# Cross attention's scores on four row tiles instead of two, with banks and orders laid out anew

### What does this kernel compute?

```python
x = layernorm(x + favor_attention(x))
q = rope(heads(x @ Wq.T + bq)); k = rope(heads(ctx @ Wk.T + bk)); v = heads(ctx @ Wv.T + bv)
scores = einsum('bhqd,bhkd->bhqk', q, k) * 16 ** -0.5      # 256 queries x 77 keys, 16 heads
out = einsum('bhqk,bhkd->bhqd', softmax(scores), v)
x = layernorm(x + merge(out) @ Wo.T + bo)
x = layernorm(x + moe_ffn(x))
```

### What does the change do?

Each 32 contraction rows (two heads) become a row tile of their own: `ktbd` holds two heads' keys per row, 2 x 77 = 154 columns, and a query tile's scores are eight calls on four row tiles, each row tile into its own bank. Heads of the cross attention's queries and keys are permuted on the host, so that a unit's heads are the same consecutive eight as before. VectorE's units keep their size, but two units become ready at once. All PSUM banks are handed out anew, and the order of the pieces in a step is changed on every engine. Among the moves on TensorE: the second query tile's scores, `probs_T` of groups 0 and 1 and `weigh_values` of unit 0 come in the following step instead of the same; VectorE keeps the maxima and differences of all four units in the same step, but takes both maxima of the first tile ahead of its differences and subtracts those of the second tile near the step's end; ScalarE's copy `kvT` and the first exponent of a sample move to the start of its following step.

```diff
+def cross_head_at(c, j):
+    return 4 * (j // 2) + 2 * c + j % 2
...
-        pairs = [pb(f"psum_{2 * n}{2 * n + 1}", 1024) for n in range(4)]
-        bank = lambda n: pairs[n // 2][:, 512 * (n % 2):512 * (n % 2 + 1)]
-        k_bank, q_bank, v_bank, n_bank, kv_bank = bank(3), bank(7), bank(1), bank(1), bank(4)
-        f_banks, ft_banks = (pairs[1], pairs[3], pairs[1], pairs[0]), (pairs[3], pairs[0])
-        num_banks, oT_bank, wo_bank, x1T_bank = (bank(7), bank(4)), bank(2), bank(6), bank(0)
-        xq_bank, qT_bank, s_banks = bank(4), bank(6), (pairs[3], pairs[1], pairs[1], pairs[3])
-        p_banks, o_banks = (bank(4), bank(5), bank(0), bank(6), bank(7)), (bank(5), bank(1))
+        psum = pb("psum", 8 * 512)
+        bank = lambda n: psum[:, 512 * n:512 * (n + 1)]
+        pair = lambda n: psum[:, 512 * n:512 * (n + 2)]
+        k_bank, q_bank, v_bank, n_bank, kv_bank = bank(6), bank(7), bank(2), bank(2), bank(2)
+        f_banks, ft_banks = (pair(0), pair(5), pair(3), pair(0)), (pair(4), pair(4))
+        num_banks, oT_bank, wo_bank, x1T_bank = (bank(2), bank(4)), bank(3), bank(3), bank(7)
+        xq_bank, qT_bank, s_banks = bank(6), bank(5), (pair(6), pair(4), pair(4), pair(0))
+        p_banks, o_banks = (bank(2), bank(6), bank(5), bank(2), bank(7)), (bank(4), bank(1))
...
-        ktbd = sb("ktbd", [P, DC, 4, LK])
+        ktbd = sb("ktbd", [P, DC, 2, LK])
...
-            def scores(b, u):
-                t, c = u // 2, u % 2
-                if u == 0:
+            def scores(b, t):
+                if t == 0:
                     after(pe, qT_out, 1, b, 1)
                     after(pe, ktbd_s, 1, b, 1)
-                for s in range(2):
-                    last = mm(s_banks[u][:, 512 * s:512 * s + 4 * LK], qT[64 * s:64 * s + 64, c, t * P:(t + 1) * P],
-                              ktbd[64 * s:64 * s + 64, c, :, :])
+                for c in range(DC):
+                    for r in range(4):
+                        rows, o = slice(32 * r, 32 * r + 32), 512 * (r % 2) + 2 * LK * c
+                        last = mm(s_banks[2 * t + r // 2][:, o:o + 2 * LK], qT[rows, c, t * P:(t + 1) * P], ktbd[rows, c, :, :])
                 last.then_inc(s_mm, 1)
...
             def s_maximum(b, u):
-                after(dve, s_mm, 4, b, u + 1)
+                after(dve, s_mm, 2, b, u // 2 + 1)
```

More of the change, by code:

```diff
@@ L287, in decoder_layer @@
                  "qc": qc[:], "qs": qs[:], "qr": qr[:], "x2c": flat(x2c, "t d")}
-        D_ = stage_d(nc, sb, spare, sem, g, x2_dram, out, (pairs[0], bank(4), pairs[1], bank(5), bank(6), bank(7)), ones, minus_half, cst, rows,
+        D_ = stage_d(nc, sb, spare, sem, g, x2_dram, out, (pair(0), bank(4), pair(2), bank(5), bank(6), bank(7)), ones, minus_half, cst, rows,
                      x2_stored, out_stored, zeroed, y1_sum, y3_sum, ft_out, y3_dram, y3_stored,
-                     (bank(2), bank(6), bank(6), bank(2), bank(6)), bank(1))
+                     (bank(3), bank(7), bank(0), bank(6), bank(4)), bank(2))
         block = ctx.enter_context(nc.Block())
@@ L420, in norms_T @@
                     pe.wait_ge(L["cst"], 16)
-                after(pe, k_out, 2, b, 2)
-                after(pe, q_out, 2, b, 2)
+                after(pe, k_out, 2, b, 1)
+                after(pe, q_out, 2, b, 1)
                 for c in range(DC):
@@ L569, in step @@
                 if A:
+                    kq_proj(a, 0, k_bank, w["ak"], k_mm)
+                if Cc:
+                    if Bb:
+                        after(pe, ft_out, 2, b, 1)
+                        after(pe, f_sub, 4, b, 4)
+                    if not Bb:
+                        after(pe, s_sub, 4, c, 2)
+                        after(pe, y2_sum, 1, c - 1, 1)
+                    scores(c, 1)
+                if second:
+                    after(pe, ft_out, 2, b, 1)
+                    pre_keys(3)
@@ new lines, in step @@
+                if A:
+                    if Bb:
+                        after(pe, kv_out, 2, b, 2)
+                    kq_proj(a, 1, q_bank, w["aq"], q_mm)
+                if Cc:
+                    if not third:
+                        after(pe, stz_s, TT, c - 1, TT)
+                    probs_T(c, 0)
+                    if A:
+                        after(pe, k_out, 2, a, 2)
+                    probs_T(c, 1)
+                if Bb:
+                    if Cc:
+                        after(pe, s_sub, 4, c, 3)
+                    if not Cc:
+                        pe.wait_ge(pre_dve, 10)
+                    features_T(b, 1)
+                    if Cc:
+                        after(pe, pt_out, GROUPS, c, 1)
+                    numerators(b, 0)
+                    numerators(b, 1)
@@ L570, in step @@
+                if A:
+                    if Cc:
+                        after(pe, s_sub, 4, c, 4)
                     if second:
                         pe.wait_ge(pre_dve, 8)
-                    if third:
-                        after(pe, s_sub, 4, c, 3)
[L574 to L585, removed]
@@ L586, in step @@
-                if Cc:
+                    features(a, 0)
+                    if Bb:
+                        after(pe, o_a, 2, b, 1)
+                    norms_T(a)
+                if Cc:
+                    if not Bb:
+                        after(pe, s_sub, 4, c, 3)
                     probs_T(c, 2)
@@ L589, in step @@
                     pre_values(0)
[L590 to L602, removed]
                 if Bb:
@@ L607, in step @@
                     transpose_rows(oT_bank, oa).then_inc(oaT_mm, 1)
+                if A:
+                    norms(a)
                 if Cc:
-                    weigh_values(c, 1)
+                    weigh_values(c, 0)
                 if Bb:
[L611 to L614, removed]
                     after(pe, oaT_out, 1, b, 1)
@@ L619, in step @@
                 if Cc:
-                    if not Bb:
-                        pe.wait_ge(D_.ix, D_.same_ready)
+                    if A:
+                        after(pe, n_out, 1, a, 1)
+                    probs_T(c, 3)
+                if second:
+                    after(pe, n_out, 1, a, 1)
+                    pre_values(1)
+                if Cc:
+                    if A:
+                        after(pe, q_out, 2, a, 2)
+                    probs_T(c, 4)
+                if second:
+                    after(pe, q_out, 2, a, 2)
+                    pre_values(2)
+                if Cc:
+                    weigh_values(c, 1)
+                if A:
+                    if second:
+                        pe.wait_ge(pre_act, 1)
+                    features(a, 1)
+                if Cc:
+                    if A:
+                        after(pe, f_sub, 4, a, 1)
+                    if not A:
+                        after(pe, s_sub, 4, c, 4)
                     weigh_values(c, 2)
                 if second:
+                    after(pe, f_sub, 4, a, 1)
                     pre_values(3)
@@ L627, in step @@
                 if A:
[L628 to L631, removed]
+                    if Bb:
+                        after(pe, y1_sum, 1, b, 1)
+                    if Cc:
+                        after(pe, o_b, 2, c, 1)
+                    features(a, 2)
                 if not A and not Bb:
@@ L665, in step @@
                 if second:
+                    pe.wait_ge(pre_dve, 12)
                     pre_centered()
                 if Bb:
-                    if not Cc:
-                        pe.wait_ge(pre_dve, 12)
+                    if A:
+                        after(pe, f_sub, 4, a, 2)
                     after(pe, x1T_out, 1, b, 1)
@@ L674, in step @@
                 if A:
-                    after(pe, n_out, 1, a, 1)
+                    if not Bb:
+                        after(pe, n_out, 1, a, 1)
+                    if second:
+                        pe.wait_ge(pre_act, 2)
                     values(a)
@@ L679, in step @@
                 if A:
-                    after(pe, f_sub, 4, a, 1)
-                    features(a, 2)
+                    if Cc:
+                        after(pe, y2_sum, 1, c, 1)
+                    if not Bb:
+                        after(pe, f_sub, 4, a, 1)
+                    if second:
+                        pe.wait_ge(pre_dve, 13)
+                        pe.wait_ge(pre_act, 4)
+                    features(a, 3)
                 if not A and not Bb:
-                    pe.wait_ge(D_.p_act, 1)
+                    after(pe, y2_sum, 1, c, 1)
                     D_.prep_constants(pe)
-                if A:
-                    after(pe, v_out, 1, a, 1)
-                    features(a, 3)
                 if Bb:
[L689 to L692, removed]
                     queries_T(b)
                 if Cc:
-                    after(pe, y2_sum, 1, c, 1)
+                    if A:
+                        after(pe, f_sub, 4, a, 3)
+                    if not A and Bb:
+                        after(pe, y1_sum, 1, b, 1)
```

(189 more changed lines are left out.)

112 lines of the change are left out of this document (26 added, 86 removed).

### Where does the old version spend its time?

The page is one execution under the profiler, slowest core; times in us unless marked ns, Lnnn a source line. Parts: engine busy times, 40 slices in busy tenths (PEclk is TensorE's granted clock), DMA queues, the critical chain, the costliest instruction groups (busy, mean ns, idle before and its releaser), DMA issues.

```text
span 441.6 us, 8130 instructions
## 1 busy us (share of the span) xinstructions
PE 400.9 (91%) x2636; PEld 312.2 (71%) x2636; DVE 313.8 (71%) x709; ACT 177.4 (40%) x278; POOL 111.3 (25%) x169
## 2 busy tenths in 40 slices
PE   4799998999999999999999999999987985999970
PEld 3578666977887797789779778977864843645650
DVE  2852487479679967977896798789778833467783
ACT  1623245545635653462565356347413421221210
POOL 3023410103311130322023031302311436142225
PEclk9999998999999999999999999999998996899985
DMA  8900010002011201201020120100010103311000
GB/s 284 363 31 26 7 48 2 1 7 73 2 49 17 66 24 28 74 0 48 6 71 24 27 75 0 48 7 24 24 30 26 50 30 100 79 32 45 24 1 25
DMA packets 26192, 20.95 MB, mean 47 GB/s; under 512 B 13297, under 2 KB 22009, under 8 KB 26042
## 3 DMA queue, kind: packets, MB, share of 16 engines
q1 hardware_dynamic: 24872, 17.83, 13.5%
q0 software_dynamic: 576, 1.31, 1.2%
q10 hardware_dynamic: 722, 1.53, 1.0%
HBM read 13.48 MB, written 6.82 MB: 46 GB/s over the span
## 4 chain that ended last, share of the span: by engine, by line
PE 74%; DVE 10%; issue 8%; ACT 4%; DMA 2%; POOL 1%; DVEq 0%; SPq 0%; ACTq 0%; POOLq 0%
PE psum L368 51%; PE psum L1641 6%; PE psum L548 4%; PE psum L494 3%; DVE smax L969 3%; PE psum L1667 2%; PE psum L480 2%; ACT qk L773 1%; PE psum L507 1%; ACT phi L788 1%; DVE pr L1794 1%; DMA weights<-in_w_aq 1%; DMA pr<-x_rows,src_row 1%; PE psum L1479 1%; POOL out L1612 1%
## 5 line engine op out<-in xcount | busy, mean ns | idle before, releaser
L788 ACT ACTIVATE phi<-phi 128x1024 f32<-128x1024 f32 x32 | 33.8, 1055 | 32.3 <-DVE phi L960 32.3
L940 DVE TENSOR_REDUCE fmax<-psum 128x16 f32<-128x1024 f32 x32 | 38.9, 1215 | 9.4 <-PE psum L368 9.4
L368 PEld LDWEIGHTS psum<-vbd,prT 128*128 128x128 f32 x320 | 38.3, 191 | 3.7 <-issue 2.1
L1231 POOL TENSOR_SCALAR rs<-mv 128x2 f32<-128x2 f32 x24 | 4.6, 192 | 139.1 <-issue 95.8
L960 DVE TENSOR_TENSOR phi<-psum,shift 128x1024 f32<-128x1024 f32 x32 | 39.1, 1221 | 0.8
L368 PE MATMUL psum<-vbd,prT 128*128 128x68 f32 (+1 forms) x320 | 39.4, 275 | 0.0
L368 PE MATMUL psum<-xT,weights 128*128 128x256 f32 x128 | 32.4, 400 | 5.6 <-DMA weights<-in_w_aq 5.6
L368 PE MATMUL psum<-projbd,qk 64*128 64x256 f32 x256 | 34.4, 396 | 1.3 <-ACT qk L773 0.8
L1641 PE MATMUL psum<-sq,w 128*128 128x512 f32 x64 | 31.6, 639 | 0.7 <-ACT sq L1689 0.7
L368 PEld LDWEIGHTS psum<-xT,weights 128*128 128x128 f32 x128 | 25.1, 201 | 9.1 <-DMA weights<-in_w_aq 5.6
L773 ACT ACTIVATE prT<-psum 128x512 f32<-128x512 f32 x40 | 23.0, 601 | 21.3 <-PE psum L548 21.1
(11 more groups left out here) (187 smaller groups left out, 796.7 us busy)
## 6 DMA issues: line engine op xcount, KB each, us to landing
xT<-in_xT SPq DMA_DIRECT2D x8, 256.0 KB, 2.6
xrow<-in_x SPq DMA_DIRECT2D x8, 256.0 KB, 2.8
w<-in_w_units SPq DMA_DIRECT2D x8, 256.0 KB, 2.7
x_rows<-x SPq DMA_DIRECT2D x8, 256.0 KB, 2.3
y_rows<-y SPq DMA_DIRECT2D x8, 256.0 KB, 2.1
out<-x SPq DMA_DIRECT2D x8, 256.0 KB, 2.1
w_units<-in_w_units SPq DMA_DIRECT2D x1, 1024.0 KB
cst<-in_cst ACTq DMA_DIRECT2D x1, 845.0 KB, 7.1
```

The lines of the kernel that those rows point to most:

```text
L368: return nc.tensor.matmul(o, l, r, start=start, stop=stop)
L788: nc.scalar.activation(f, f, ACT.Exp).then_inc(f_exp, 1)
L940: nc.vector.tensor_reduce(fmax[:, u, :], f_banks[u][:].rearrange("p (h m) -> p h m", m=M), AX_X, ALU.max).then_inc(f_max, 1)
```

### How fast was the old version?

| what | value |
|---|---|
| time, median of 3 runs (lowest to highest) | 442.33 us (441.94 to 444.6) |
| the profiled execution's own time / its span | 443.47 us / 441.6 us |
| mean granted TensorE clock | 0.967 of full |
| PE busy | 400.9 us, 91% of the span |
| PEld (weight loads, overlapping PE) | 312.2 us, 71% |
| DVE busy | 313.8 us, 71% |
| ACT busy | 177.4 us, 40% |
| POOL busy | 111.3 us, 25% |
| PE in the chain that ended last | 74% |
| DVE in the chain that ended last | 10% |

### Faster or slower?

Change in run time: +0.85%.

The kernel after takes 446.84 us (median of 7 runs, 444.72 to 448.57), the kernel before 442.65 us in the runs beside it; the ratio is 1.0085, 95% interval 1.0061 to 1.011. It is slower by 0.9%, 4.2 us. The forecast was 436.5 us. All times in this document are medians of the runs with a mean granted TensorE clock of 0.95 or more, which leaves out one run of the row tiles alone (660.91 us at 0.58), one of the last experiment (601.82 us at 0.64) and three of the kernel before.

A forecast was written before the change was run, and what follows sets the result against it. TensorE was taken to bound the kernel where the change acts: 442.3 us less 7.8 for faster scores, plus 2 for waits and drain, gave 436.5 us. The range was 428.5 to 446 us with 8 in 10.

The forecast's parts named there:

- four row tiles run side by side and halve the scores' time on TensorE: Scores on TensorE: half as many columns pass one after the other, saving 1.3 us a sample, 7.8 us over six samples.
- the new orders and banks cost 2 us: Losses set against the gain: 1 us for waits in the steps and 1 us for the last sample's drain.
- a microsecond taken from TensorE in a steady step is a microsecond of the end: Steady steps: TensorE, busy 49.54 us of 50, sets the time; its order matters only where it creates or removes waits.
- the banks cost about 1 us in all: Steady steps: scores fill four banks at once, a subtraction frees two after 0.80 us; waits 0.1 to 0.2 us a step.
- the drain grows by 1 us: Last sample: second tile's scores, all transposes and first weighing move into the next step, where TensorE already idles; 1 us allowed.
- The way to slower that was named: Scores: four tiles' loads and passes do not overlap, plus 3 us of waits, about 451 us; slower by over 1%: 0.18.

The follow-up runs named there:

- the last experiment: Kernel after, with the second score unit's difference ahead of the gate and the last sample's drain ordered as in the kernel before: 441.7 us, ratio 0.9973.

### Why was the prediction wrong?

**The main cause.** The kernel came out 0.9% slower, 446.84 us against 442.65 (ratio 1.0085, 1.0061 to 1.011), since the orders and banks that came with the four row tiles cost more than the row tiles saved. With these orders and banks but the scores on two row tiles again the kernel took 452.7 us, 9.3 us above the kernel before; four row tiles took 5.9 us off that. The forecast, 436.5 us with a range of 428.5 to 446, counted 7.8 us of gain and only 2 us of loss.

**That four row tiles run side by side and halve the scores' time on TensorE** was right in the main. A sample's scores hold TensorE for 1.48 us instead of 3.06 us. Part of that comes from standing in two groups instead of three; in the same order, two row tiles take 1.24 us a query tile and four take 0.74 us, and a whole step falls from 40.18 to 39.02 us. The forecast said 1.3 us a sample, the step shows 1.16; it said 7.8 us in all, and 5.9 were measured.

**That the new orders and banks cost 2 us, 1 us for waits in the steps and 1 us for the drain,** is the step that failed: they cost 9.3 us. The forecast allowed 0.1 to 0.2 us of new waits a step. In the kernel with the new orders and banks and two row tiles TensorE idles 1.41 us a step against 0.36 before, and a step takes 40.18 us against 39.05; with four row tiles the idle time is 1.28 us. So the steps after are as long as before, 39.02 us against 39.05, though TensorE has less to do (47.66 us busy of 50 instead of 49.54). In the new layout a query tile's two units, a unit being the part of its scores that VectorE takes in one operation, are computed in one go and become ready together, with two row tiles too. What this, the new orders and the new banks each cost was not taken apart.

**That a microsecond taken from TensorE in a steady step is a microsecond of the end** held on the new orders, where 1.0 us less of score matmuls made a step 1.16 us shorter. It failed on the old ones. With the row tiles put into the old orders alone the kernel took 459.1 us, 16 us more than before, with 2.9 us of waits a step. There the scores of one tile go to VectorE (0.8 us a maximum, 0.8 us a difference), to ScalarE (0.7 us) and back as transposes on TensorE in the same step. Those transposes started 3.46 us after the scores before, without a wait, and 3.49 us after them with the faster scores, with a wait of 0.76 us: the old order left just the time for that chain that the slower scores filled. A busy share of 99% says that TensorE waits for nothing; it does not say by how much the others are ahead of it. So the row tiles could not be had on the old order as it stood.

**That the banks cost about 1 us in all** missed one shared pair. In the new layout a query tile's scores take four of eight banks, and the transposes of the first feature tile write a pair of them. They wait 0.67 us in each step until VectorE has taken the second unit's difference, which stands behind two operations of another sample; they wait as long with two row tiles in this layout. With that difference ahead of the two operations a step takes 38.25 us, and the kernel 441.5 us: 5.3 us less than the kernel after, 0.4% less than the kernel before (0.9964, 0.9937 to 0.9991). The Trainium skill (TensorEngine Tiling (Array Packing), "PSUM Bottleneck") says that tiling speeds up TensorE and not the evacuation of PSUM, which may become the bottleneck. The trace agrees on the first: a tile's scores take 0.74 us and VectorE's two maxima and two differences of it 3.2 us, as long as before. VectorE did not become the bottleneck as a whole (40.85 us busy of 50), but one of its reads held TensorE up in every step.

**That the drain grows by 1 us** was mis-sized: from the last sample's numerators (the matmuls that begin the end of its linear attention) to the store of its rows it grew from 45.75 to 50.65 us, 4.9 us. With the new orders and banks but two row tiles it took 49.80 us, so most of it comes with the orders. The forecast saw that scores, transposes and a weighing move into the following step. It did not see that VectorE's order had changed there too: in the last step four reductions of the routed part (2.45 us) stood ahead of the last sample's divisions. With them behind, the transposes that follow the divisions came 1.8 us earlier, and the kernel took 443.65 us (ratio to before 1.0012, 0.9991 to 1.0033), 3.2 us less than the kernel after; 1.4 us of this the edit does not explain. A trial to order the whole drain as before, on top of the earlier difference that gave 441.5 us, took 441.7 us and shortened this stretch by 0.95 us only. The granted clock blurs these stretches: it was 0.58 from 333 to 337 us before and 0.64 to 0.79 from 331 to 343 us after, but 1.00 throughout in the run with two row tiles and its 49.80 us. How the other 3 us of the 4.9 divide is open.

**The way to slower that was named,** row tiles whose loads and passes do not overlap (451 us), did not occur: sixteen loads of 0.18 us each ended within 0.58 us. The kernel became slower for another reason.

**What stays open.** 1.69 us of the 3.9 us between the two profiled executions lie between the issue of the last sample's store and the gather that waits for it (3.08 us before, 4.77 after). In the six other profiled executions it was 3.1 us once and 4.6 to 5.5 us five times, in programs that share this part, also in two that keep the old orders. Nothing in the change was shown to cause it.

### What carries over to other kernels?

When the engine that is 99% busy is made faster, the gain ends where the next chain through the other engines closes: before counting it, take each result that goes out to another engine and comes back in the same step, and see how much time passes between its return and its use. Where a shorter burst that fills more banks at once brings an order of its own, judge that order first without the faster burst: here it cost 9.3 us, and the faster burst gave back 5.9. Look at the last iteration separately, since work moved into the next step has nothing to hide behind there, and on every engine.

### What did the runs show of the hardware?

- Going from two row tiles of 308 columns to four of 154 did not halve the time: 1.24 us to 0.74 us for a query tile's scores, a factor of 1.7. The sixteen weight loads (each 0.18 us) ended within 0.58 us, so they overlap with each other and with the matmuls.
- The time of the same matmuls changes from run to run by where the clock falls. Sixteen matmuls of 308 columns early in the program took 6.11 us in the profiled execution of the kernel after, at a granted clock of 0.72 from 26 to 32 us, and 4.41 us in that of the kernel with the target reductions moved, at 1.00, where the program is still the same; TensorE had idled 1.83 us just before them in both. That is 1.70 of the 1.85 us by which the numerators of sample 1 stood later in the first. The two rows, first after, then the other, and in the same order the rows of the stretch from 20 to 40 us, where the third number from the end is the granted clock (0.91 and 1.00):

```profile
25.93 6.11 PE L374 MATMUL psum<-weights 128*128 128x308 f32 x16 [1.83 <-DVE ktt L1109]
```

```profile
25.78 4.41 PE L374 MATMUL psum<-weights 128*128 128x308 f32 x16 [1.83 <-DVE ktt L1109]
```

```profile
20.00:40.00 20.00, 18.17 (x109) 14.30 (x108) 8.72 (x16) 7.00 (x11) 5.05 (x7) 0.91 0.15 43
```

```profile
20.00:40.00 20.00, 18.17 (x125) 15.07 (x124) 9.42 (x19) 7.28 (x11) 5.24 (x7) 1.00 0.19 51
```

- From the issue of the same 256 KB store to the gather that waits for it passed 3.08 us in two of the eight profiled executions and 4.62 to 5.46 us in six, with nothing in the programs that tells the two kinds apart.
